# A bidirectional state-space layer on eight cores: a score slot for two quarters of the convolution, weight transfers first, and another order in every queue

### Which function is being tuned?

```python
xn = layernorm(x)                          # x: (8, 4096, 1024), one sequence for each core
# branch, once forward and once on the reversed tokens with its own conv, dt_bias, A, D
z, xBC, dt = split(xn @ in_proj_w.T)       # 2048, 2048 + 64 + 64, 16
dt  = softplus(dt + dt_bias)
xBC = silu(b + sum_k shift(xBC, k) * w[:, k])            # causal, 4 taps
h_t = h_{t-1} * exp(dt_t * A) + dt_t * x_t B_t           # 16 heads, 128 x 64
y_t = h_t C_t + D * x_t
yz  = y * silu(z);  branch = yz * rsqrt(mean(yz * yz) + 1e-5) * norm_w
s = (branch_fw + reverse(branch_bw)) @ out_proj_w.T
g = silu(mx_quantize(xn) @ mx_quantize(weight).T + bias) # blocks of 32, FP6 E2M3 grid
out = x + s * g
```

### Which lines change?

Three things are changed. From the third group on, convolution units 2 and 4 take their PSUM slot from the ring `M.sc` and not from `M.cv`. GpSimd issues the casting weight transfers (`weights()`) before it centers the first tokens. And the calls in the programs of all five engines stand in another order; no operation is added or removed. In the last backward group VectorE forms the forward taps (`conv_weights(False, ...)`) ahead of `de(NC)` and `cf(NC)`, and SyncE issues `spread(NG)` and the loads of the first forward groups elsewhere.

```diff
         pe.wait_ge(V.one("cd_out", (0 if back else 6) + (t0 + blocks - 1) // 3))
-        slot = M.bank["conv", n, u] = M.cv.take(pe, V.conv_out(n, 1 if u == 0 else 4 * u + 1))
+        ring = M.sc if n >= 2 and u in (2, 4) else M.cv
+        slot = M.bank["conv", n, u] = ring.take(pe, V.conv_out(n, 1 if u == 0 else 4 * u + 1))
...
@@ TensorE, forward groups
+        if not last:
+            conv(p, 0)
         w(k, 0)
-        if not last:
-            conv(p, 0)
         w(k, 1)
         if g:
+            o(ci - 2, 0, 0)
+            o(ci - 2, 0, 1)
+        w(k + 1, 0)
+        w(k + 1, 1)
+        if g:
             f(ci - 1, 1)
-        w(k + 1, 0)
-        if g:
-            o(ci - 2, 0, 0)
-        w(k + 1, 1)
         y(k, 0)
         s(k, 0)
-        if g:
-            o(ci - 2, 0, 1)
-        h(k)
-        if not last:
-            conv(p, 1)
         y(k, 1)
-        s(k, 1)
         if g:
             o(ci - 2, 1, 0)
-        y(k + 1, 0)
-        s(k + 1, 0)
-        if not last:
+        s(k, 1)
+        h(k)
+        if not last:
+            conv(p, 1)
             cb(p)
...
@@ VectorE, backward groups (the turn is where last holds)
+        ed(k + 1, 0)
+        if not last:
+            split(p, 2)
+        if last:
+            conv_weights(False, 0)
+        em(k + 1, 1)
+        guess(k, 1)
...
-            conv_weights(False, 2)
-            de(NC)
-            conv_weights(False, 3)
...
-            conv_weights(False, 4)
-            conv_weights(False, 5)
+        if not last:
+            de(2 * p + 1)
+        if last:
+            de(NC)
+            cf(NC + 1)
...
@@ GpSimd, start
-    center(0)
     weights()
-    center(1)
     halo(0, 0)
     halo(0, 1)
+    center(0)
+    halo(0, 2)
+    halo(0, 3)
+    center(1)
...
@@ SyncE, forward groups
     for g in range(NG):
...
-        if not last:
-            spread(p)
         if g == 0:
             wo_load(0)
-            y_load(NC)
-        if g < NG - 2:
-            x_load(p + 1, 0)
         if not last:
             rows(p)
-        if g == 0:
-            wo_load(1)
-        if not last:
-            xm(p, 0)
-            bt(p)
-            z_load(2 * p)
...
```

More of the change, by code:

```diff
@@ L644, in tensor_program @@
     x(0, 0)
+    xt_turn(2)
     x(0, 1)
-    xt_turn(2)
+    x(0, 2)
     cum(0)
-    x(0, 2)
     xt_turn(3)
+    x(0, 3)
     x(1, 0)
-    x(0, 3)
+    x(0, 4)
+    x(0, 5)
     x(1, 1)
-    x(0, 4)
     x(1, 2)
     x(1, 3)
-    x(0, 5)
+    xd_turn(0)
+    conv(0, 0)
     x(0, 6)
@@ L659, in tensor_program @@
     x(1, 4)
-    conv(0, 0)
+    x(0, 8)
     x(1, 5)
+    conv(0, 1)
+    bt_turn()
     x(1, 6)
-    conv(0, 1)
-    xd_turn(0)
-    x(1, 7)
[L666 to L674, removed]
+    cb(0)
+    z(0, 0)
+    xm_turn(0)
+    conv(0, 2)
+    z(0, 1)
+    conv(0, 3)
+    x(1, 7)
+    xm_turn(1)
+    conv(0, 4)
     z(0, 2)
[L676 to L679, removed]
     xm_turn(2)
-    z(1, 0)
     conv(1, 0)
     xm_turn(3)
+    z(0, 3)
+    x(1, 8)
+    conv(1, 1)
     xd_turn(1)
+    z(1, 0)
+    conv(1, 2)
+    cb(1)
     z(1, 1)
-    conv(1, 1)
-    cb(1)
+    second_slot()
+    z(1, 2)
     xd_turn(2)
-    z(1, 2)
+    conv(1, 3)
     z(1, 3)
-    conv(1, 2)
     xd_turn(3)
-    conv(1, 3)
+    conv(1, 4)
     z(2, 0)
+    w(0, 0)
     z(2, 1)
-    conv(1, 4)
-    w(0, 0)
     w(0, 1)
@@ L705, in tensor_program @@
             z(k + 1, 3)
+        if n and not last:
+            x(p, 0)
+        if n:
             w(k, 0)
+            w(k, 1)
         if not last:
             dt(p)
-        if n:
-            w(k, 1)
         if n and not last:
-            x(p, 0)
             x(p, 1)
+            x(p, 2)
         w(k + 1, 0)
-        if n and not last:
-            x(p, 2)
         w(k + 1, 1)
@@ L750, in tensor_program @@
             z(2 * p, 1)
-            conv(p, 2)
         if not last:
             z(2 * p, 2)
+        if n and not last:
+            conv(p, 2)
+            conv(p, 3)
+        if last:
+            part_banks()
+        if not last:
             z(2 * p, 3)
-        if n and not last:
-            conv(p, 3)
-        if not last:
             z(2 * p + 1, 0)
             z(2 * p + 1, 1)
+            z(2 * p + 1, 2)
         if n and not last:
@@ L1009, in scalar_program @@
     std(0)
+    rates()
     std(1)
@@ L1012, in scalar_program @@
     std(2)
-    rates()
     xt_turned(1)
+    x(0, 0)
     softplus(0)
-    x(0, 0)
-    xt_turned(2)
-    log_dt(0)
     std(3)
     x(0, 1)
+    xt_turned(2)
+    xt_turned(3)
     x(0, 2)
-    xt_turned(3)
     x(0, 3)
+    x(0, 4)
     x(1, 0)
-    x(0, 4)
     x(1, 1)
+    log_dt(0)
+    x(1, 2)
     carry_decays(0)
     x(0, 5)
+    x(0, 6)
+    xd_turned(0)
+    x(1, 3)
     input_decays(0)
[L1030 to L1033, removed]
     x(0, 7)
     conv(0, 0)
+    x(1, 4)
+    bt_turned()
     x(1, 5)
-    x(1, 6)
[L1038 to L1048, removed]
+    x(0, 8)
+    conv(0, 1)
+    cb(0)
+    z(0, 0)
+    conv(0, 2)
+    xm_turned(0)
+    z(0, 1)
+    x(1, 6)
     conv(0, 3)
     xm_turned(1)
-    z(0, 2)
     conv(0, 4)
-    z(0, 3)
+    x(1, 7)
     xm_turned(2)
     conv(1, 0)
+    z(0, 2)
+    z(0, 3)
     xm_turned(3)
+    x(1, 8)
+    conv(1, 1)
     z(1, 0)
+    cb(1)
     xd_turned(1)
+    conv(1, 2)
     z(1, 1)
-    conv(1, 1)
-    cb(1)
     z(1, 2)
-    conv(1, 2)
+    conv(1, 3)
     xd_turned(2)
-    conv(1, 3)
+    conv(1, 4)
     z(1, 3)
     xd_turned(3)
-    conv(1, 4)
     for n in range(NG):
@@ L1074, in scalar_program @@
             z(k + 1, 3)
-        ex(k, 0)
+        if n < NG - 2:
+            std(2 * n + 4)
         if n and not last:
             x(p, 0)
-        if n < NG - 2:
-            std(2 * n + 4)
+        ex(k, 0)
         ex(k, 1)
+        if n and not last:
+            x(p, 1)
         if not last:
@@ L1083, in scalar_program @@
         if n and not last:
-            x(p, 1)
+            x(p, 2)
         ex(k + 1, 0)
         ex(k + 1, 1)
-        if n and not last:
-            x(p, 2)
         if not last:
@@ L1108, in scalar_program @@
             z(2, 0)
+            z(2, 1)
+        if n and not last:
+            conv(p, 0)
+            z(2 * p, 0)
         square(k + 1, 0)
@@ L1111, in scalar_program @@
             x(p, 8)
[L1112 to L1115, removed]
+            conv(p, 1)
+            cb(p)
         square(k + 1, 1)
         if n and not last:
-            z(2 * p, 0)
-            conv(p, 1)
-            cb(p)
             z(2 * p, 1)
@@ L1578, in vector_program @@
         guess(k, 3)
+        if last:
+            conv_weights(False, 1)
+        if n < NG - 2:
+            mean(2 * n + 5)
+            quantize(("m", 2 * n + 4), (1,))
+            quantize(("m", 2 * n + 4), (2,))
+            xn(2 * n + 5)
+            quantize(("m", 2 * n + 4), (3,))
+        if last:
+            conv_weights(False, 2)
         gate(k + 1, 0)
+        if last:
+            conv_weights(False, 3)
         if n < NG - 2:
-            xn(2 * n + 5)
+            quantize(("m", 2 * n + 4), (4, 5, 6, 7))
+        if not last:
+            lt(p)
         gate(k + 1, 1)
         if n < NG - 2:
-            quantize(("m", 2 * n + 4), (1,))
+            quantize(("m", 2 * n + 5), (1,))
+        if last:
+            conv_weights(False, 4)
         if not last:
[L1586 to L1589, removed]
+            cf(2 * p)
+        if last:
+            conv_weights(False, 5)
+        guess(k + 1, 1)
+        if not last:
+            de(2 * p)
         if last:
@@ L1880, in gpsimd_program @@
         last = p == NG
+        if n < NG - 2:
+            center(2 * n + 4)
+        if last:
+            zero_state(1)
         if n and not last:
             halo(p, 0)
-        if n < NG - 2:
-            center(2 * n + 4)
+            halo(p, 1)
+        if 2 <= n <= 9:
+            scaled(("tile", n - 2))
         if n and not last:
-            halo(p, 1)
             halo(p, 2)
             halo(p, 3)
-        if 2 <= n <= 9:
-            scaled(("tile", n - 2))
-        stmp(k + 1)
+        if last:
+            zero_bias()
+        if n and not last:
+            halo(p, 4)
         root(k, 0)
@@ L2258, in sync_program @@
     x_store(1, 2)
+    spread(0)
+    third()
+    z_store(0)
     xm(1, 0)
-    u(4)
     x_store(0, 3)
+    xd_store(("m", 1))
+    x_store(1, 3)
+    xm(1, 1)
     xd_store(("m", 2))
-    bc_store(0)
-    xm(1, 1)
-    x_store(1, 3)
-    u(5)
+    z_store(1)
+    bc_store(1)
+    bias_store()
     xd_store(("m", 3))
     xm(1, 2)
-    bc_store(1)
+    xm(1, 3)
     bt(1)
-    bias_store()
-    z_store(1)
-    xm(1, 3)
     for n in range(NG):
@@ L2281, in sync_program @@
             xd(("m", 2 * n + 3))
-        if 1 <= n <= 8:
-            tile(n - 1)
-        if n and n < NG - 1:
-            xd_store(("m", 2 * n + 3))
+        if n and not last:
+            x_store(p, 0)
         if last:
@@ L2289, in sync_program @@
             xt(2 * n + 4)
+        if n == 2:
+            skip_load()
```

(139 more changed lines are left out.)

355 lines of the change are left out of this document (156 added, 199 removed).

### Where does the old version spend its time?

The page is one execution under the profiler, slowest core; times in us unless marked ns, Lnnn a source line. Parts: engine busy times, 40 slices in busy tenths (PEclk is TensorE's granted clock), DMA queues, the critical chain, the costliest instruction groups (busy, mean ns, idle before and its releaser), DMA issues.

```text
span 1372.6 us, 39628 instructions; the slowest of 8 cores (1345.2 to 1372.6 us)
## 1 busy us (share of the span) xinstructions
PE 1225.8 (89%) x13321; PEld 784.9 (57%) x13474; DVE 978.1 (71%) x1579; ACT 825.0 (60%) x1624; POOL 731.9 (53%) x949
## 2 busy tenths in 40 slices
PE   4887899989999999999998378998889999999997
PEld 3745675667666776667765244555555555555553
DVE  4428788789887987777763466677777677777772
ACT  2556566666675767767666276566656556566650
POOL 5235566556764666665652533554555555555543
PEclk9997999999999999999999568999999999999999
DMA  8976699998989789976976799999999999999993
GB/s 165 184 184 121 168 208 198 199 209 224 228 195 209 203 196 197 234 181 182 206 171 165 203 238 245 222 247 240 234 246 226 243 242 253 257 247 282 229 285 108
DMA packets 433008, 290.86 MB, mean 212 GB/s; under 512 B 307039, under 2 KB 377439, under 8 KB 432298
## 3 DMA queue, kind: packets, MB, share of 16 engines
q1 hardware_dynamic: 426122, 275.44, 87.0%
q0 software_dynamic: 6688, 12.88, 6.4%
HBM read 150.19 MB, written 84.94 MB: 171 GB/s over the span
## 4 chain that ended last, share of the span: by engine, by line
PE 33%; SPq 24%; DMA 16%; issue 10%; DVE 8%; ACT 5%; POOL 3%; DVEq 0%; POOLq 0%; ACTq 0%; another core or an unknown queue 0%
SPq L1970 14%; SPq L1967 10%; PE ps L467 9%; PE ps L455 7%; PE ps L613 4%; PE ps L498 4%; DMA xtm<-cvx 4%; DMA ar<-wz 3%; DMA g<-dl 3%; DMA ar<-wob 2%; PE ps L599 2%; ACT cvx L915 2%; PE ps L551 2%; DMA sp_y<-yz 1%; PE ps L531 1%
## 5 line engine op out<-in xcount | busy, mean ns | idle before, releaser
L915 ACT ACTIVATE cvx<-ps,cbt 128x256 bf16<-128x256 f32 x512 | 201.0, 477 | 192.3 <-DMA xtm<-cvx 117.1
L455 PE MATMUL ps<-xt,ar 128*128 128x256 bf16 x2048 | 241.9, 275 | 11.5 <-ACT stg L889 8.2
L467 PE MATMUL ps<-ar,xt 128*128 128x512 bf16 x947 | 230.9, 387 | 18.9 <-DMA ar<-wz 6.2
L613 PE MATMUL ps<-ar 128*128 128x512 bf16 x966 | 226.7, 379 | 13.6 <-issue 8.2
L455 PEld LDWEIGHTS ps<-xt,ar 128*128 128x128 bf16 x2048 | 197.7, 99 | 42.0 <-issue 14.1
L1819 POOL TENSOR_SCALAR rr<-rr 128x1 f32<-128x1 f32 x192 | 80.6, 420 | 229.5 <-DVE rr L1409 217.5
L1383 DVE TENSOR_TENSOR yz<-ps,sz 128x1024 bf16<-128x1024 f32 x128 | 156.2, 1220 | 48.0 <-PE ps L568 44.0
L498 PE MATMUL ps<-stg,cd 64*64 64x256 bf16 x4000 | 141.1, 282 | 37.8 <-ACT cvx L915 22.9
L467 PEld LDWEIGHTS ps<-ar,xt 128*128 128x128 bf16 x1024 | 95.4, 99 | 129.5 <-issue 29.3
L982 ACT ACTIVATE sq<-yz 128x1024 bf16<-128x1024 bf16 x128 | 135.4, 1058 | 53.0 <-DVE yz L1383 50.7
L1805 POOL TENSOR_TENSOR stmp<-st,dec 128x1024 f32<-128x1024 bf16 x62 | 130.6, 2107 | 65.9 <-DVE st L1392 56.3
(11 more groups left out here) (140 smaller groups left out, 1887.2 us busy)
## 6 DMA issues: line engine op xcount, KB each, us to landing
u<-u SPq DMA_DIRECT2D x52, 512.0 KB, 5.4
sp_z<-sz SPq DMA_DIRECT2D x32, 512.0 KB, 4.6
g<-dl SPq DMA_DIRECT2D x64, 256.0 KB, 7.8
sp_y<-yz SPq DMA_DIRECT2D x32, 512.0 KB, 3.9
sz<-sp_z SPq DMA_DIRECT2D x32, 512.0 KB, 5.9
sp_x<-stg SPq DMA_DIRECT2D x61, 256.0 KB, 3.4
stg<-sp_x SPq DMA_DIRECT2D x60, 259.0 KB, 5.5
out<-u SPq DMA_DIRECT2D x22, 512.0 KB, 5.0
```

What stands on the lines that cost most here:

```text
L455: t = e.matmul(slot[:, b * G:(b + 1) * G], M.wx[j - 1][:, k, b * 128:(b + 1) * 128], xt[:, k, :], start=k == 0, stop=k == 7)
L467: t = e.matmul(slot, xt[:, i, c * Q:(c + 1) * Q], M.wz[nq][:, i, :], start=i == 0, stop=i == 7)
L613: t = e.matmul(slot, M.yt[ci % 2][:, k, :], M.wo[:, k, nh * 512:(nh + 1) * 512], start=k == 0, stop=k == 15)
L915: e.activation(dst[:, j, :], slot[:, at:at + G], AF.Silu, bias=M.cbt[:, t0 + j:t0 + j + 1]).then_inc(S["conv_out"], 1)
```

### How fast was the old version?

| quantity | before |
|---|---|
| time, median of 3 runs | 1376.73 us (1376.52 to 1383.24) |
| time of the profiled execution | 1374.13 us |
| its span on the slowest core (core 4) | 1372.6 us |
| PE, PEld busy | 1225.8 us (89%), 784.9 us (57%) |
| DVE, ACT, POOL busy | 978.1 us, 825.0 us, 731.9 us |
| chain that ended last | PE 33%, SPq 24%, DMA 16%, issue 10%, DVE 8% |
| moved by DMA | 290.86 MB, mean 212 GB/s |

### Faster or slower?

The kernel now needs 1.1% less time.

The changed kernel took 1356.93 and 1367.17 us, against 1375.29 to 1383.24 us of before; the ratio is 0.9891, with a 95% interval of 0.9847 to 0.9936, so about 15 us less. The profiled execution took 1356.93 us.

The account below looks back on a forecast made before the run. The prediction saw TensorE waiting at the turn and start, and forward groups bound by transfers. Taps 10, slots 3, start 5, backward groups 3, less 3 in forward groups, gave 18 us saved, to 1358 us, within 1337 to 1378.

Parts of the forecast that it names:

- the turn between the directions: Between backward and forward groups: TensorE's 13.23 us wait for forward taps and 1.88 us waits between convolution quarters would shrink.
- The taps: Before the first forward convolution: forward taps formed ahead of a waiting copy return 10 of TensorE's 13.23 us wait.
- copy that waits for a transfer: On VectorE before the first forward convolution: a copy waiting for a transfer, behind which the forward taps were formed; TensorE stood 13.23 us.
- The slots at the turn: Between the convolution's quarters: score slots for alternate quarters save 3 of 5.6 us, as ScalarE needs about 1.9 us per quarter.
- The start: Kernel start: casting weight transfers issued first save 5 of TensorE's 9.5 us weight waits, as they compete with the tokens' first loads.
- The backward groups: Backward groups: TensorE is busy nearly always; its 10.2 us of waits on the small convolution's output shrink by 3 us.
- The forward groups: Forward groups: bound by transfers of unchanged amount, TensorE 90% busy; nothing gained, and 3 us lost to reordered waits.
- The strongest way to the other side: Some 30 groups: quarters two and four hold score slots, delaying scores, outputs and states 2 us each; about 1400 us.

### Why was the prediction right, with terms that were not?

The forecast was 1358 us and faster, 18 us saved. The measured ratio, 0.9891 (0.9847 to 0.9936), is 1361.6 us on a time before of 1376.62 us, so 15 us saved; the two executions that it counts took 1356.93 and 1367.17 us. The direction and the main place hold. That the size was met so closely is in part luck: no term of the sum measured what it was given, but for the 3 us of the convolution slots, and misses on both sides offset each other.

- **The main cause is the turn between the directions.** From the first gate product (VectorE's first product of output and gate in a group) of the last backward group to that of the first forward group the cores took 47.1 us before and 38.2 us changed, 8.9 us less, and clear of the scatter (46.3 to 48.7 us on single cores against 37.2 to 40.0 us); 3.8 us of it come back in the next group. Two local edits make most of it: with the forward taps formed early and the alternate score slots put into the old kernel, and all else left, the turn took 39.5 us, nothing came back behind it, and the ratio was 0.9917 (0.9873 to 0.996). Over several executions the mean core of that kernel was 8.9 us faster than that of the kernel before (1356.7 against 1365.6 us).
- **The taps: mechanism right, size off.** The prediction took 10 of the 13.23 us for which TensorE waited for the taps. Alone in the old kernel they were worth 4.4 us of the turn, and taken out of the changed kernel they cost 5.2 us. With the taps early in the old kernel TensorE still waited 7.85 us there, for GpSimd's clearing of a halo. That clearing had not stood close behind: before, it was done 9.3 us ahead of the end of the wait (764.39 against 773.69 us). The edit pushed it back, from 12.5 to 16.6 us after the start of the stretch: small operations of GpSimd ahead of it, 0.2 to 0.3 us each otherwise, lasted as long as the forming of taps that now ran beside them on VectorE (1.92 us in one case), and nine of them took 9.0 us instead of 5.5. The changed kernel has the clearing earlier in GpSimd's queue (11.9 us), and there the wait is 5.01 us and ends with the taps again. The "copy that waits for a transfer", which the prediction held to be what delayed the taps, itself waited only 2.63 us before (VectorE's timeline, core 4); the rest was other work ahead of the taps and the taps themselves:

```profile
770.67 0.17 DVE L1347 CAST dec<-g 128x8 f32<-128x8 bf16 x1 [2.63 <-DMA g<-dl]
```

- **The slots at the turn: 3 us forecast, 3.2 us measured** in the old kernel (42.7 to 39.5 us), and the waits of 1.88 us between quarters fell to 0.17. In the changed kernel the slots are worth 4.3 us at the turn, of which 3.2 come back in the next group.
- **The start: forecast 5 us shorter, measured 1.8 us longer** (112.2 to 114.0 us), where the prediction failed outright. It priced the weights' place alone, with the competition for the tokens' loads as a small discount, and put the new order of all other calls at the start at nothing. Four kernels tell the two apart. In the old order the first gate product came at 111.5 us with the weights behind the first centering and at 118.6 us with the weights first; in the new order it came at 119.7 and at 114.0 us. So the new order alone costs about 8 us, the weights first alone cost 7.1 us, and together they nearly cancel. The competition was no small discount: the tokens' third and fourth tiles took 23.8 us (median) to land instead of 6.4, VectorE stood 15.8 us for the third, and TensorE waited 34.5 us for normalised tokens, not 13.7. The Trainium skill, in "DMA: Bandwidth & Descriptors", section "Queues, rings and completion order", says that each transfer engine takes turns between the queues with work; the late landing agrees with that, as 8 x 512 KB of x weights and more were queued beside 1 MB of tokens, though no run here separates the queues. Why the new order covers the late tokens in part is not shown.
- **The backward groups: forecast 3 us shorter, measured 3.3 us longer in the mean** (594.8 to 598.1 us), inside the scatter of the cores. TensorE's 10.2 us of waits on the small convolution's output did go, and 9.4 us on late transposes and 6.3 us on step sums came in.
- **The forward groups: forecast 3 us longer, measured 5.4 us shorter in the mean** (groups 17 to 31, 481.8 to 476.4 us), and 3.8 us longer from group 16 to 17, which the old order does in 36.7 us and the three kernels with the new order and the score slots in 40.3 to 41.0. Three further kernels with the old forward order took 485.0 to 488.0 us for groups 17 to 31, two with the new one 482.3 and 483.1. That points to some 4 us for the new order, but cores of one kernel differ by more, and it is not shown. The reason given for this term, that the forward groups are bound by transfers, is contradicted: with one convolution slot in the changed kernel TensorE waited 2.6 us for it in each forward group, and these were longer by 2.6 us on average, so nothing of the wait was hidden behind the transfers.
- **The strongest way to the other side did not come.** The fear was that score slots held by the convolution would delay scores and states by 2 us in each of some 30 groups; less savings of 21 us that is about 1416 us, not the 1400 us that was written. What one slot costs was far larger: taking the slots out of the changed kernel, with the fourth quarter put behind the second half of the feed-forward matmul, cost 62 us (ratio 1.0338 against 0.9891). TensorE then waited 2.6 us in each forward group for the slot, which ScalarE frees only behind its part of that half. How much of the 62 us is the slots and how much the moved quarter is not separated.

A part of the result is scatter. The core that set the time before took 396.3 us for groups 1 to 10, where the mean was 387.8; the changed kernel's profile has no core above 392.0. The slowest cores differ by 17.3 us, the means of the two profiles by 8.6, and neither is a measure by itself: the mean core of the profile before, 1356.6 us, lies below that of all 34 other executions counted of that kernel (1356.8 to 1372.2 us). The changed kernel's own figure rests on two executions. Two kernels that differ from it in one thing, with the taps late or the tokens first, took some 11 us longer by their ratios, though the stages that these edits touch changed by 5.2 and 5.7 us; so the true gain may be nearer the lower end of the interval, 9 us.

What stays open: why group 16 to 17 costs 3.8 us more in the new order (with one slot it took 37.3 us, so the slots are part of it), and how much of the forward groups' 5.4 us is real.

### What carries over to other kernels?

Before a long wait is priced, look for what would end it next, and for what the edit itself makes later. Here 13.2 us of waiting were worth 4.4 to 5.2 us: the work moved ahead in VectorE's queue slowed GpSimd beside it and pushed back, by 4 us, a clearing there that the same matmuls need, and a wait of 7.85 us stayed. An order of calls and the number of buffers are one design: the slots gave 3.2 us in the old order, and without them the new one was 62 us slower, so test a buffer in the order that will use it. Moving a bulk transfer ahead of a small one that starts the pipeline is a trade, which changed the start by -5.7 us in one order of the work and by +7.1 us in another. One profile of eight cores is one sample: the stage at the turn repeats within 3 us from core to core, the long stretches differ by 10 us and more.

### What did the runs show of the hardware?

A load's time to landing depended strongly on what was issued beside it: the same 512 KB of tokens landed in 6.4 us with the weights issued after them and in 23.8 us (25.3 in the old order) with the weights issued ahead, in medians of the issues in 0:40 us.

A share of the transfer engines above 1 did not hide TensorE's waits: with one convolution slot the share was 1.04 in 1000:1070 us, and groups 17 to 31 were longer by 2.6 us each on average, as much as the wait.

Small operations of GpSimd lasted as long as some of VectorE's beside them. An operation on 128x1 elements took 0.34 us at 760.11 us in the kernel before, and 1.92 us, from 772.52 us, in the one with the taps alone, where VectorE formed two taps from 772.57 to 774.39 us.

TensorE's clock is low at the turn. In the kernel before (core 4) it fell behind a wait of 2.30 us; four matmuls took 0.60 us and the next four of the same form 1.01 us:

```profile
747.86 0.60 PE L531 MATMUL ps<-rh,lts 128*128 128x256 bf16 x4 [2.30 <-ACT e L973]
748.77 1.01 PE L531 MATMUL ps<-rh,lts 128*128 128x256 bf16 x4 [0.32 <-ACT e L973]
```

These rows are the turn itself, from the first gate product of group 15 to that of group 16, of the kernel before (core 4), the changed one (core 6) and the old kernel with taps and slots (core 1); the number after POOL's is the granted clock:

```profile
751.86:799.54 47.68, 21.20 (x263) 14.45 (x260) 23.29 (x33) 19.55 (x34) 17.99 (x28) 0.50 0.82 189
```

```profile
752.27:791.85 39.58, 19.90 (x260) 14.00 (x257) 24.63 (x35) 19.26 (x35) 17.98 (x28) 0.54 0.96 260
```

```profile
763.60:802.10 38.50, 18.51 (x264) 13.36 (x262) 25.79 (x34) 19.52 (x34) 18.07 (x28) 0.59 0.91 240
```

Before, the whole stretch ran at 0.50, the lower of the two levels (1.2 GHz), on this core; in the other two a small part of it ran at the upper one. As means over the eight cores the clock of the turn was 0.53 before, 0.57 changed and 0.59 in the old kernel with both edits. The Trainium skill, in "TensorE: Matmul & The Clock Gate", Part 1, names the same two states. The 5.2 us that the late taps cost the changed kernel are not clock: its turn had 0.58 with them, and 0.57 without. The gain of the slots can be clock in part: in the old kernel with both edits the second pair of quarters took 2.83 us where the first pair took 3.63 us, and the mean clock of the turn was 0.59 there and 0.55 with the taps alone; no run here separates the two.
